# Experts' down weights moved from SBUF to DRAM, beside the up weights

## The chip, the cores and the metric

The kernel runs on one core of a Trainium2 chip. Its time is the device time of one execution in microseconds (us); a kernel is given by the median of its runs.

## The reference

8192 tokens (32 sequences of 256) of 128 channels pass through three stages in float32: half a mixture of experts, a retention block, and the same half mixture again.

```python
x = x + 0.5 * ffn(layernorm(x))
x = x + retention(layernorm(x))
x = x + 0.5 * ffn(layernorm(x))

# ffn, xf = tokens x 128, HIDDEN = 512, 8 experts, top 2
shared = gelu(xf @ Wfc_s + bfc_s) @ Wproj_s + bproj_s
gate   = normalised top-2 of softmax(xf @ Wr)
routed = sum_e gate[:, e] * (gelu(xf @ Wfc[e] + bfc[e]) @ Wproj[e] + bproj[e])
ffn    = shared + routed
```

Both ffn stages use the same weights.

## The kernel before

**Jobs.** Each ffn (a "layer", 0 or 1) is cut into 56 jobs of 512 tokens: 16 shared jobs (numbers 0 to 15 of the layer) and then 40 routed jobs, 20 for either half of the tokens. A routed job holds tokens of one expert; the first, fifth, ninth and thirteenth job of a half are "pair" jobs, 256 tokens of one expert and 256 of another. The hidden size of 512 is four chunks. Each product is done three times in float32r, with values split into a rounded part (hi) and a remainder (lo): hi x hi, hi x lo, lo x hi. So a job has 12 matmuls of 512 columns (or 24 of 256) for the up product, 12 for the down product, and 8 transposes.

**Routing.** The tokens of a half are normalised, scored, and given slots (VectorE, `choose_and_place`; the second half's runs in small steps between the jobs, the last of them at job 19, line 740). GpSimd then scatters them to DRAM (`x_slots`) with 64 indirect DMAs (line 854). A half's routed jobs can start when its scatters are done. The results go to `y_slots` in DRAM, and are gathered from there by GpSimd (line 866) and added by VectorE.

**Order of a job on the engines.** TensorE, for job i: up(i), transposes for job i+1, transposes back of job i-2, down(i-1). ScalarE: `take_y`(i-2) (adds the down bias, frees the down bank of PSUM), `hidden`(i) (the gelus, line 504), `take_x`(i+1) (x_hi, line 479), `take_rows`(i-2) with the store to `y_slots` (line 533), and in the shared stage of layer 0 also `round_weights`. VectorE: x_lo (line 784), the update of x, the splits of the hidden values (lines 792, 794), then `split_weights`, routing steps or combines.

**Weights.** A weight "set" is what one expert's job needs: up hi and lo (512 + 512 values a partition), down hi and lo (as many), 4 up biases, 1 down bias. A pair job takes two sets, so a layer uses 48 and the kernel 96. In the shared stage of layer 0, during jobs 5 to 14, ScalarE rounds the weights of experts 1 to 8 (lines 448, 449) and VectorE forms the remainders (584, 585). The up parts go through a ring of two buffers (`up_out`, which are the `w_down` buffers) and are saved to DRAM (`up_rows`, line 240); `round_weights` of expert e waits for the save of expert e-2. SyncE issues all these saves, waits for them, and then goes on to the routed jobs. The down parts stay in SBUF for all nine experts (`down_hi`, `down_lo`).

For a routed job SyncE reads the expert's number from a table and loads its up set from DRAM into a ring of three (line 270), when the gelus of the set three before are done. It does so behind the load of the job's tokens (line 261), which waits for the half's scatters. ScalarE copies the down set from `down_hi`/`down_lo` into a ring of two, `w_down` (`place_down`, lines 492 and 493), between the second and the third gelu of a job, at places that `down_schedule` fixes.

Of the kernel before, what the change touches and what calls it, by code (L numbers as in the profile page):

```python
# [46 lines left out]
UP_SETS, STAGES = 3, 3  # L47
# [5 lines left out]
UP_ROW, UP_STRIDE = ROW + CH, ROW + 16  # L53
# [42 lines left out]
def down_schedule(jobs):  # L96

    users, slots, last = set_users(jobs), {}, -1
    for s, (job, i) in sorted(users.items()):
        free = users[s - 2][0]["n"] + 2 if s >= 2 else 0  # L100
        at = min(max(job["n"], free, last + (i > 0)), job["n"] + 1)
        assert at >= free
        slots.setdefault(at, []).append(s)
        last = at
    return slots


def ffn_programs(nc, m):
# [21 lines left out]
    users, down_slots = set_users(jobs), down_schedule(jobs)  # L130

    x, up_shared, down_hi, down_lo, ident = m["x"], m["up_shared"], m["down_hi"], m["down_lo"], m["ident"][:]
# [6 lines left out]
    w_up = [sb(f"w_up{i}", [P, UP_ROW], F32R) for i in range(UP_SETS)]  # L139
    w_down = [sb(f"w_down{i}", [P, 2, HID], F32R) for i in range(2)]  # L140
    up_out = w_down
# [6 lines left out]
    def up_parts(s):  # L148

        return w_up[s % UP_SETS][:, 0:HID], w_up[s % UP_SETS][:, HID:ROW]  # L150
# [6 lines left out]
    bias_up = [w_up[i][:, ROW:UP_ROW].bitcast(F32) for i in range(UP_SETS)]  # L157
    bias_down = [sb(f"bias_down{i}", [P, 1]) for i in range(2)]
# [12 lines left out]
    up_saved, bias_saved = [sem(f"up_saved{i}") for i in range(2)], sem("bias_saved")  # L171
# [9 lines left out]
    up_ready, down_ready = [sem(f"up_ready{i}") for i in range(UP_SETS)], sem("down_ready")  # L181
# [12 lines left out]
    def up_weights_at(s):  # L194

        return 16 * (s // UP_SETS + 1)
# [15 lines left out]
    def sync_load(sp):  # L212
# [13 lines left out]
        sp.dma_start(m["up_rows"][:, 1:, ROW:UP_ROW], biases[:, 1:, 0:CH]).then_inc(bias_saved, 16)  # L226
# [7 lines left out]
        for i in range(2):  # L234
            sp.wait_ge(up_saved[i], 16 * (NE // 2))
# [27 lines left out]
    def place_up(sp, job):  # L263

        sp.wait_ge(table_done, 2 * job["layer"] + job["half"] + 1)
        for at, s in enumerate(job["sets"]):
            e = sp.value_load(table[0:1, job["entry"] + at:job["entry"] + at + 1], min_val=1, max_val=NE)
            if s >= UP_SETS:
                sp.wait_ge(gelu_done, CH * (users[s - UP_SETS][0]["n"] + 1))
            sp.dma_start(w_up[s % UP_SETS][:].bitcast(F32), m["up_rows"][:, ds(e, 1), 0:UP_ROW].squeeze(1)).then_inc(up_ready[s % UP_SETS], 16)  # L270

    def sync_jobs(sp, layer):
        for job in of_layer[layer]:
            if job["routed"]:
                load_job(sp, job)
                place_up(sp, job)
# [79 lines left out]
    def tensor_jobs(pe, layer):  # L356
# [11 lines left out]
        def up(job):  # L368
            n = job["n"]
            pe.wait_ge(x_lo_done, n + 1)  # L370
            for s in job["sets"]:
                pe.wait_ge(up_ready[s % UP_SETS], up_weights_at(s))
# [13 lines left out]
        def down(job):  # L386
# [57 lines left out]
    def round_weights(act, e):  # L444
        act.wait_ge(loaded_w[e % STAGES], 32 * (e // STAGES + 1))
        if e > 2:
            act.wait_ge(up_saved[e % 2], 16 * ((e - 1) // 2))
        act.activation((up_out[e % 2] if e else up_shared)[:, 0, :], stage[e % STAGES][:, 0:HID], ACT.Copy)
        act.activation(down_hi[:, e, :], stage[e % STAGES][:, HID:], ACT.Copy).then_inc(w_hi_done, 1)
# [22 lines left out]
    def scalar_jobs(act, layer):  # L472
# [8 lines left out]
        def place_down(s):  # L481

            job, at = users[s]
            act.wait_ge(table_done, 2 * layer + job["half"] + 1)
            if layer == 0:
                act.wait_ge(w_lo_done, EX)
                act.wait_ge(up_saved[s % 2], 16 * (NE // 2))
            e = act.value_load(table[0:1, job["entry"] + at:job["entry"] + at + 1], min_val=1, max_val=NE)
            if s >= 2:
                act.wait_ge(y_taken, users[s - 2][0]["n"] + 1)  # L490
            for i, part in enumerate((down_hi, down_lo)):
                act.activation(w_down[s % 2][:, i, :], part[:, ds(e, 1), :].squeeze(1), ACT.Copy)
            act.activation(bias_down[s % 2][:], biases[:, ds(e, 1), CH:CH + 1].squeeze(1), ACT.Copy).then_inc(down_ready, 1)

        def hidden(job):
            n = job["n"]
            bias = [bias_up[s % UP_SETS][:] for s in job["sets"]] or [biases[:, 0, 0:CH]]
            for c in range(CH):
# [7 lines left out]
                if c == 1:  # L506
                    for s in down_slots.get(n, ()):
                        if users[s][0]["layer"] == layer:
                            place_down(s)

        def take_y(job):
            n = job["n"]
            act.wait_ge(down_half, 2 * n + 2)
            if job["routed"]:
                act.wait_ge(down_ready, job["sets"][-1] + 1)
            if not job["first"]:
                act.wait_ge(y_turned, n)
            bias = [bias_down[s % 2][:] for s in job["sets"]] or [biases[:, 0, CH:CH + 1]]
# [1198 lines left out]
```

## Time and profile before

| | |
|---|---|
| median of 3 runs | 1550.24 us (1550.23 to 1550.53) |
| the profiled execution | 1547.58 us |
| its span, first to last instruction | 1545.8 us |
| TensorE busy | 1326.0 us, 86% of the span |
| VectorE busy | 1092.5 us, 71% |
| ScalarE busy | 1003.2 us, 65% |
| GpSimd busy | 930.4 us, 60% |
| moved by DMA | 224.53 MB, 145 GB/s over the span |

PE is TensorE, PEld its weight load, DVE VectorE, ACT ScalarE, POOL GpSimd, and SPq and ACTq the sequencers' own queues that issue DMAs. Numbers after L are lines of the kernel. A number in square brackets at the end of a timeline row is the idle time of the engine before it and what ended it; in a row of a group, "x96 | 60.7, 632" is the count, the busy us and the mean ns of one. Layer 0 runs from the start to about 474 us, the retention from there to about 1003 us, layer 1 to about 1458 us, and the last gathers to the end.

### The profile page before, as it was taken

What the parts mean: (1) busy time and instruction counts of PE and PEld (TensorE: products, weight loads), DVE (VectorE), ACT (ScalarE), POOL (GpSimd) and SP (SyncE); (2) the same over time, 40 slices, a digit from 0 to 9 for tenths busy, and PEclk for the clock granted to TensorE, in tenths of its full rate; (3) what the DMA queues carried; (4) which work ended last, traced back from release to release, by engine and by line L of the source; (5) the groups of instructions that cost most, each with busy time, mean ns of one, the idle gap of its engine ahead of it and who ended that gap; (6) DMA issues with size and microseconds to landing.
All of it is one profiled execution on the core that took longest, in us unless ns stands there. A gap on an engine that the chain in (4) does not pass through costs nothing.

```text
span 1545.8 us, 31133 instructions
## 1 busy us (share of the span) xinstructions
PE 1326.0 (86%) x10776; PEld 1027.1 (66%) x10776; DVE 1092.5 (71%) x2304; ACT 1003.2 (65%) x1846; POOL 930.4 (60%) x744
## 2 busy tenths in 40 slices
PE   5798899989994999999999999778999997999600
PEld 5576778878883666666666666466887786888500
DVE  6777886657884888888878787477777765688622
ACT  1476578868882777777777777416656786788500
POOL 2388418744672588878555555525871588266576
PEclk9999999999996899999999999858999999999955
DMA  9614357756763554545344443000114675677522
GB/s 288 168 46 169 123 162 212 213 170 185 216 207 99 178 173 142 168 150 160 138 138 138 138 140 136 1 1 25 40 44 147 189 232 150 190 217 216 148 80 75
DMA packets 204988, 224.53 MB, mean 145 GB/s; under 512 B 17824, under 2 KB 159520, under 8 KB 204832
## 3 DMA queue, kind: packets, MB, share of 16 engines
q1 hardware_dynamic: 146208, 167.98, 35.4%
q0 software_dynamic: 16384, 33.59, 7.2%
q10 hardware_dynamic: 42240, 20.98, 4.6%
q8 instruction: 86, 1.41, 0.4%
q14 instruction: 70, 0.57, 0.1%
HBM read 132.29 MB, written 90.19 MB: 144 GB/s over the span
## 4 chain that ended last, share of the span: by engine, by line
PE 39%; POOL 13%; issue 8%; DVE 4%; ACT 2%; DMA 1%; ACTq 0%; SPq 0%; POOLq 0%; DVEq 0%
POOL x_slots L854 9%; PE psum L1035 7%; PE psum L1054 6%; PE psum L1069 6%; POOL ring L866 2%; PE psum L1109 2%; PE psum L1006 2%; PE psum L1080 1%; PE psum L1101 1%; PE psum L381 1%; PE psum L383 1%; PE psum L382 1%; PE psum L1007 1%; PE psum L1008 1%; PE psum L400 1%
## 5 line engine op out<-in xcount | busy, mean ns | idle before, releaser
L866 POOL DMA_INDIRECT ring<-y_slots,slot x256 | 276.6, 1081 | 177.8 <-DMA y_slots<-ffn_y_rows 67.5
L794 DVE TENSOR_TENSOR ffn_h_lo<-ffn_h,ffn_h_hi 128x1024 fp32r<-128x1024 f32 x224 | 274.5, 1225 | 7.8
L854 POOL DMA_INDIRECT x_slots<-ffn_xn_late,slot x128 | 160.3, 1252 | 131.1 <-DVE slot L740 92.7
L504 ACT ACTIVATE ffn_h<-psum,ffn_w_up 128x512 f32<-128x512 f32 (+1 forms) x384 | 214.9, 616 | 21.2 <-PE psum L383 16.9
L854 POOL DMA_INDIRECT x_slots<-xn_early,slot x128 | 151.2, 1182 | 90.3 <-DVE slot L740 53.6
L1464 POOL TENSOR_TENSOR ret_ssum<-ret_ssum,ret_power 128x32 f32<-128x32 f32 x32 | 174.3, 5447 | 42.9 <-DVE ret_ssum L1372 42.7
L784 DVE TENSOR_TENSOR ffn_x_lo<-psum,ffn_x_hi 128x512 fp32r<-128x512 f32 x112 | 77.1, 689 | 166.4 <-ACT ffn_x_hi L479 165.9
L1204 ACT ACTIVATE ret_absed<-ret_masked 128x1536 f32<-128x1536 f32 x128 | 190.0, 1484 | 1.5 <-PE psum L1069 0.4
L1348 DVE TENSOR_TENSOR ret_masked<-psum,ret_mask 128x512 f32<-128x512 f32 x256 | 174.2, 681 | 21.9 <-PE psum L1035 17.7
L1198 ACT ACTIVATE ret_masked<-psum 128x256 f32<-128x256 f32 x256 | 96.9, 380 | 104.3 <-DVE ret_masked L1348 103.8
L792 DVE CAST ffn_h_hi<-ffn_h 128x1024 fp32r<-128x1024 f32 x224 | 154.7, 691 | 4.1 <-PE psum L402 3.8
L381 PE MATMUL psum<-ffn_x_hi,ffn_w_up 128*128 128x512 f32 (+1 forms) x384 | 140.2, 365 | 15.5 <-DVE ffn_x_lo L784 13.2
L400 PE MATMUL psum<-ffn_h_hi,ffn_w_down 128*128 128x512 f32 (+1 forms) x384 | 144.3, 376 | 0.9 <-issue 0.8
L776 DVE SCALAR_TENSOR_TENSOR x<-ring,gate,x 128x128 f32<-128x128 f32 x256 | 87.3, 351 | 78.4 <-DMA ring<-y_slots,slot 65.4
L402 PE MATMUL psum<-ffn_h_hi,ffn_w_down 128*128 128x512 f32 (+1 forms) x384 | 137.5, 358 | 0.0
L401 PE MATMUL psum<-ffn_h_lo,ffn_w_down 128*128 128x512 f32 (+1 forms) x384 | 137.0, 357 | 0.0
L382 PE MATMUL psum<-ffn_x_lo,ffn_w_up 128*128 128x512 f32 (+1 forms) x384 | 136.9, 356 | 0.0
L383 PE MATMUL psum<-ffn_x_hi,ffn_w_up 128*128 128x512 f32 (+1 forms) x384 | 136.9, 356 | 0.0
L1035 PE MATMUL psum<-ret_qk 32*128 32x128 f32 (+1 forms) x1024 | 127.8, 328 | 8.2 <-ACT ret_masked L1198 4.6
L1035 PEld LDWEIGHTS psum<-ret_qk 32*128 32x128 f32 x1024 | 77.4, 186 | 54.0 <-issue 33.1
L504 ACT ACTIVATE ffn_h<-psum,biases 128x512 f32<-128x512 f32 x128 | 83.7, 688 | 45.3 <-PE psum L383 43.5
L1069 PE MATMUL psum<-ret_absed,ret_pick 128*32 128x256 f32 (+1 forms) x2048 | 109.6, 332 | 0.0
(176 smaller groups left out, 3084.6 us busy)
## 6 DMA issues: line engine op xcount, KB each, us to landing
ffn_w_up<-up_rows SPq DMA_DIRECT2D x96, 514.0 KB, 4.1
qk_copies<-ret_parts SPq DMA_DIRECT2D x128, 256.0 KB
ret_qk<-qk_copies SPq DMA_DIRECT2D x32, 1024.0 KB
ffn_xj<-x_slots SPq DMA_DIRECT2D x80, 256.0 KB, 4.3
y_slots<-ffn_y_rows ACTq DMA_DIRECT2D x80, 256.0 KB
x_slots<-ffn_y_rows SPq DMA_DIRECT2D x40, 256.0 KB, 4.1
up_rows<-ffn_w_down SPq DMA_DIRECT2D x8, 512.0 KB, 4.1
ring<-y_slots,slot POOLq DMA_INDIRECT x256, 3.0
```

Source lines behind the costliest of these rows:

```text
L381: pe.matmul(bank, hi, x_hi[:, cols], start=True, stop=False)
L400: pe.matmul(y_ps[:, cols], hi, a_hi, start=(c == 0 and cols.start == 0), stop=False)
L504: last = act.activation(to[:, cols], up_ps[c % UP_RING][:, cols], ACT.Gelu_apprx_tanh, bias=added[:, c:c + 1])
L792: dve.tensor_copy(h_hi[s][:], buf[:]).then_inc(hi_done, 1)
L794: dve.tensor_tensor(h_lo[s][:], buf[:], h_hi[s][:].bitcast(F32), ALU.subtract).then_inc(lo_done, 1)
L854: pool.indirect_dma_start(m["x_slot_rows"][half], slots_of(half, k), xn_rows(half * HALF + k // 2), None)\
L866: pool.indirect_dma_start(ring[:, k % G_RING, :], None, m["y_slot_rows"][half], slots_of(half, k % BLOCKS))\
L1035: last = pe.matmul(out, k, q, start=True, stop=True)
L1069: last = pe.matmul(a_ps[rows, j * P:SEQ], one, absed[r % A_RING][:, quarter, cols], start=(r == 0 and j == 0), stop=(r == QUADS - 1 and j ...
L1204: act.activation(absed[q % A_RING][:], masked[q][:], ACT.Abs).then_inc(abs_done, 1)
L1348: dve.tensor_tensor(masked[p // 2][:, heads, 0:2 * P], s_ps[:, p % 2, :, P:3 * P], mask[:].unsqueeze(1).to_broadcast([P, 2, 2 * P]), ALU.m ...
L1464: pool.tensor_tensor(ssum[:], ssum[:], power[:], ALU.pow).then_inc(root_done, 1)
```

## The change

Down parts and down bias of a set go to DRAM beside the up parts, in one row of 2053 values a partition. A set is one transfer of 8.2 KB a partition (before: 4.1 KB, and a copy on ScalarE), into a ring of five (before: three for up, two for down). A set's buffer is now freed when y of its job has been taken (before: the up buffer when its gelus were done, the down buffer when y was taken). The down parts of experts 1 to 8 are no longer kept in SBUF; a save holds up and down parts, 1 MB in place of 512 KB, still through two buffers. `down_schedule`, `place_down` and the waits on `down_ready` go.

```diff
-UP_SETS, STAGES = 3, 3
+SETS, STAGES = 5, 3
-UP_ROW, UP_STRIDE = ROW + CH, ROW + 16
+WHOLE = 2 * ROW
+SET_ROW, SET_STRIDE = WHOLE + CH + 1, WHOLE + 16
...
-    w_up = [sb(f"w_up{i}", [P, UP_ROW], F32R) for i in range(UP_SETS)]
-    w_down = [sb(f"w_down{i}", [P, 2, HID], F32R) for i in range(2)]
-    up_out = w_down
+    w_set = [sb(f"w_set{i}", [P, SET_ROW], F32R) for i in range(SETS)]
+    split_out = w_set[SETS - 2:]
...
+    def down_parts(s):
+
+        return w_set[s % SETS][:, ROW:ROW + HID], w_set[s % SETS][:, ROW + HID:WHOLE]
+
+    def split_parts(e):
+
+        if e == 0:
+            return [(both[:, 0, :], both[:, 1, :]) for both in (up_shared, down_shared)]
+        return [(split_out[e % 2][:, at:at + HID], split_out[e % 2][:, at + HID:at + ROW]) for at in (0, ROW)]
...
         sp.wait_ge(w_lo_done, e + 1)
-        sp.dma_start(m["up_rows"][:, e, 0:ROW], up_out[e % 2][:].rearrange("p i n -> p (i n)").bitcast(F32)).then_inc(up_saved[e % 2], 16)
+        sp.dma_start(m["set_rows"][:, e, 0:WHOLE], split_out[e % 2][:, 0:WHOLE].bitcast(F32)).then_inc(set_saved[e % 2], 16)
...
-            if s >= UP_SETS:
-                sp.wait_ge(gelu_done, CH * (users[s - UP_SETS][0]["n"] + 1))
-            sp.dma_start(w_up[s % UP_SETS][:].bitcast(F32), m["up_rows"][:, ds(e, 1), 0:UP_ROW].squeeze(1)).then_inc(up_ready[s % UP_SETS], 16)
+            if s >= SETS:
+                sp.wait_ge(y_taken, users[s - SETS][0]["n"] + 1)
+            sp.dma_start(w_set[s % SETS][:].bitcast(F32), m["set_rows"][:, ds(e, 1), 0:SET_ROW].squeeze(1)).then_inc(set_ready[s % SETS], 16)
...
         def down(job):
-            if job["routed"]:
-                pe.wait_ge(down_ready, job["sets"][-1] + 1)
-            weights = [(w_down[s % 2][:, 0, :], w_down[s % 2][:, 1, :]) for s in job["sets"]]\
-                or [(down_hi[:, 0, :], down_lo[:, 0, :])]
+            weights = [down_parts(s) for s in job["sets"]] or [(down_shared[:, 0, :], down_shared[:, 1, :])]
...
     def round_weights(act, e):
         act.wait_ge(loaded_w[e % STAGES], 32 * (e // STAGES + 1))
         if e > 2:
-            act.wait_ge(up_saved[e % 2], 16 * ((e - 1) // 2))
+            act.wait_ge(set_saved[e % 2], 16 * ((e - 1) // 2))
...
-        def place_down(s):
-            ...
-            for i, part in enumerate((down_hi, down_lo)):
-                act.activation(w_down[s % 2][:, i, :], part[:, ds(e, 1), :].squeeze(1), ACT.Copy)
-            act.activation(bias_down[s % 2][:], biases[:, ds(e, 1), CH:CH + 1].squeeze(1), ACT.Copy).then_inc(down_ready, 1)
```

## Rows read from the trace of the kernel before

**Rows 1.** The page: busy us, share of the span and instructions of each engine.

```profile
PE 1326.0 (86%) x10776; PEld 1027.1 (66%) x10776; DVE 1092.5 (71%) x2304; ACT 1003.2 (65%) x1846; POOL 930.4 (60%) x744
```

**Rows 2.** Windows: stretch, length, busy time and count by engine, clock, DMA share, GB/s.

```profile
0.00:40.00 40.00, 20.30 (x96) 19.75 (x96) 24.67 (x114) 7.10 (x11) 10.04 (x20) 1.00 1.01 290
200.00:322.00 122.00, 116.91 (x646) 98.08 (x646) 87.09 (x121) 100.61 (x204) 78.23 (x63) 1.00 0.64 187
333.00:465.00 132.00, 129.57 (x724) 109.14 (x724) 104.29 (x162) 112.47 (x229) 75.74 (x63) 1.00 0.68 203
...
1318.00:1446.00 128.00, 125.64 (x709) 106.49 (x708) 101.27 (x158) 109.01 (x223) 71.48 (x62) 1.00 0.71 209
```

**Rows 3.** Groups by line: ScalarE's copies of down weights and biases.

```profile
L492 ACT ACTIVATE ffn_w_down<-down_hi 128x512 fp32r x96 | 60.7, 632 | 5.6 <-issue 2.9
L492 ACT ACTIVATE ffn_w_down<-down_lo 128x512 fp32r x96 | 59.5, 620 | 0.0
...
L493 ACT ACTIVATE ffn_bias_down<-biases 128x1 f32 x96 | 18.3, 191 | 0.0
```

**Rows 4.** Waits: who waited for whom, total us, times, longest.

```profile
POOL x_slots L854 <- DVE slot L740: 146.3, 4, 50.5
...
ACT ffn_w_down L448 <- DMA up_rows<-ffn_w_down: 16.2, 6, 4.1
...
PE psum L365 <- DMA ffn_xj<-x_slots: 13.4, 3, 7.6
```

**Rows 5.** Timeline of SyncE's queue in the shared stage: saves, first job, first sets.

```profile
149.77 25.31 SPq L240 DMA_DIRECT2D up_rows<-ffn_w_down  x4
177.42 0.38 SPq L261 DMA_DIRECT2D ffn_xj<-x_slots  x1
178.85 1.92 SPq L270 DMA_DIRECT2D ffn_w_up<-up_rows  x2
```

**Rows 6.** Timeline of ScalarE: first and last of six waits for a save.

```profile
118.55 0.63 ACT L448 ACTIVATE ffn_w_down<-ffn_stage_stage 128x512 fp32r<-128x512 f32 x1 [4.13 <-DMA up_rows<-ffn_w_down]
...
159.56 0.63 ACT L448 ACTIVATE ffn_w_down<-ffn_stage_stage 128x512 fp32r<-128x512 f32 x1 [0.65 <-DMA up_rows<-ffn_w_down]
```

**Rows 7.** Timeline of VectorE: waits in two jobs of the shared stage.

```profile
131.63 0.16 DVE L595 SCALAR_TENSOR_TENSOR shifted<-mv,rstd 128x4 f32<-128x4 f32 x1 [3.48 <-POOL rstd L832]
...
142.67 0.69 DVE L784 TENSOR_TENSOR ffn_x_lo<-psum,ffn_x_hi 128x512 fp32r<-128x512 f32 x1 [3.28 <-ACT ffn_x_hi L479]
```

**Rows 8.** Timeline of TensorE: the first routed job of either layer begins.

```profile
186.31 0.36 PE L381 MATMUL psum<-ffn_x_hi,ffn_w_up 128*128 128x256 f32 x1 [0.69 <-DMA ffn_w_up<-up_rows]
...
1169.82 0.36 PE L381 MATMUL psum<-ffn_x_hi,ffn_w_up 128*128 128x256 f32 x1 [1.40 <-DMA ffn_w_up<-up_rows]
```

**Rows 9.** Timeline of SyncE's queue where either second half's first sets are issued.

```profile
326.19 1.44 SPq L270 DMA_DIRECT2D ffn_w_up<-up_rows  x2
...
1310.24 1.44 SPq L270 DMA_DIRECT2D ffn_w_up<-up_rows  x2
```

**Rows 10.** Timeline of TensorE: first up product of either second half.

```profile
333.24 0.36 PE L381 MATMUL psum<-ffn_x_hi,ffn_w_up 128*128 128x256 f32 x1
...
1318.17 0.28 PE L381 MATMUL psum<-ffn_x_hi,ffn_w_up 128*128 128x256 f32 x1
```

**Rows 11.** The up weights' tile and the stores' queue: landing times; packets, MB, share.

```profile
DMA to landing us min/median/max: 3.2/4.1/5.7
...
q10 hardware_dynamic: 6864, 3.41, 12.6%
```

**Rows 12.** Windows: one microsecond in which loads of up weights fill the DMA engines.

```profile
1169.00:1170.00 1.00, 0.18 (x1) 0.22 (x2) 0.96 (x3) 0.14 (x1) 0.00 (x0) 1.00 1.03 391
```

**Rows 13.** Timeline of TensorE: a whole job's product after a pair job.

```profile
408.05 0.50 PE L381 MATMUL psum<-ffn_x_hi,ffn_w_up 128*128 128x512 f32 x1 [0.44 <-DVE ffn_x_lo L784]
```

**Rows 14.** Timeline of VectorE: the wait ahead of the second half's slots.

```profile
1184.15 0.69 DVE L784 TENSOR_TENSOR ffn_x_lo<-psum,ffn_x_hi 128x512 fp32r<-128x512 f32 x1 [3.60 <-ACT ffn_x_hi L479]
...
1191.84 0.69 DVE L784 TENSOR_TENSOR ffn_x_lo<-psum,ffn_x_hi 128x512 fp32r<-128x512 f32 x1 [0.17 <-ACT ffn_x_hi L479]
```

More of the change, by code:

```diff
@@ L93, in set_users @@
     return {s: (job, i) for job in jobs for i, s in enumerate(job["sets"])}
[L96 to L105, printed above, removed]
 def ffn_programs(nc, m):
@@ L156, in ffn_programs @@
     h_lo = [sb(f"h_lo{i}", [P, 2 * JOB], F32R) for i in range(2)]
-    bias_up = [w_up[i][:, ROW:UP_ROW].bitcast(F32) for i in range(UP_SETS)]
-    bias_down = [sb(f"bias_down{i}", [P, 1]) for i in range(2)]
+    bias_up = [w_set[i][:, WHOLE:WHOLE + CH].bitcast(F32) for i in range(SETS)]
+    bias_down = [w_set[i][:, WHOLE + CH:SET_ROW].bitcast(F32) for i in range(SETS)]
     y_sb, y_rows = xf[0], sb("y_rows", [P, SUB, P])
@@ L170, in ffn_programs @@
     w_hi_done, w_lo_done = sem("w_hi_done"), sem("w_lo_done")
-    up_saved, bias_saved = [sem(f"up_saved{i}") for i in range(2)], sem("bias_saved")
+    set_saved, bias_saved = [sem(f"set_saved{i}") for i in range(2)], sem("bias_saved")
     cleared, stored, preset = [sem(f"cleared{i}") for i in range(2)], sem("stored"), sem("preset")
@@ L180, in ffn_programs @@
     x_turned, x_hi_done, x_lo_done = sem("x_turned"), sem("x_hi_done"), sem("x_lo_done")
-    up_ready, down_ready = [sem(f"up_ready{i}") for i in range(UP_SETS)], sem("down_ready")
+    set_ready = [sem(f"set_ready{i}") for i in range(SETS)]
     up_done, gelu_done, hi_done, lo_done = sem("up_done"), sem("gelu_done"), sem("hi_done"), sem("lo_done")
@@ L261, in load_job, with place_set @@
         sp.dma_start(xj[ordinal % 2][:], rows_of(m["x_slots"], job)).then_inc(x_loaded[ordinal % 2], 16)
-    def place_up(sp, job):
+    def place_set(sp, job):
         sp.wait_ge(table_done, 2 * job["layer"] + job["half"] + 1)
@@ L275, in sync_jobs @@
                 load_job(sp, job)
-                place_up(sp, job)
+                place_set(sp, job)
     def sync_store(sp, half):
@@ L479, in take_x @@
             act.activation(x_hi[:], t_ps, ACT.Copy).then_inc(x_hi_done, 1)
-        def place_down(s):
[L483 to L490, printed above, removed]
-            for i, part in enumerate((down_hi, down_lo)):
-                act.activation(w_down[s % 2][:, i, :], part[:, ds(e, 1), :].squeeze(1), ACT.Copy)
-            act.activation(bias_down[s % 2][:], biases[:, ds(e, 1), CH:CH + 1].squeeze(1), ACT.Copy).then_inc(down_ready, 1)
         def hidden(job):
             n = job["n"]
-            bias = [bias_up[s % UP_SETS][:] for s in job["sets"]] or [biases[:, 0, 0:CH]]
+            bias = [bias_up[s % SETS] for s in job["sets"]] or [biases[:, 0, 0:CH]]
             for c in range(CH):
@@ L505, in hidden @@
                 last.then_inc(gelu_done, 1)
[L506 to L509, printed above, removed]
         def take_y(job):
@@ L513, in take_y @@
             act.wait_ge(down_half, 2 * n + 2)
-            if job["routed"]:
-                act.wait_ge(down_ready, job["sets"][-1] + 1)
             if not job["first"]:
                 act.wait_ge(y_turned, n)
-            bias = [bias_down[s % 2][:] for s in job["sets"]] or [biases[:, 0, CH:CH + 1]]
+            bias = [bias_down[s % SETS] for s in job["sets"]] or [biases[:, 0, CH:CH + 1]]
             for cols, added in zip(shares(job), bias):
@@ L546, in scalar_jobs @@
         take_y(mine[-2])
-        for s in down_slots.get(mine[-1]["n"] + 1, ()):
-            if users[s][0]["layer"] == layer:
-                place_down(s)
         if mine[-2]["routed"]:
@@ L1497, in build @@
 def build(nc, x, const, mask, decay, w_qk, b_qk, w_vg, b_vg, w_o, b_o, wfc_s, wproj_s, wr, wfc, wproj, biases,
-          x_slots, y_slots, up_rows, qk_copies, out):
+          x_slots, y_slots, set_rows, qk_copies, out):
     ctx = ExitStack()
```

33 lines of the change are left out of this document (17 added, 16 removed).

## The prediction

> **What bounds the kernel now.** I read the page first [rows 1]: TensorE is busy for 86% of the span, VectorE 71%, ScalarE 65%. An average settles nothing for a kernel of stages, so I read the windows next [rows 2]. The reader is to see two things there. In the second half of the routed jobs TensorE is busy for 129.6 of 132 us in layer 0 and 125.6 of 128 us in layer 1, so it sets the pace there, at 132 / 20 = 6.6 us a job. And the DMA engines are already busy for 0.64 to 0.71 of the time in the routed stages, with some 203 / 0.68 = 299 GB/s at full share.
>
> Then the waits [rows 4]. GpSimd waits 146 us for VectorE's slot numbers; the second half of a layer can't begin before its 64 scatters are done, and they can't begin before the slots, which VectorE works out between jobs 17 and 19. So the jobs up to number 19 are on the path; then GpSimd's scatters are; and jobs 20 to 35 run beside them with time to spare, since TensorE waits at the end of them for the first tokens of the second half (13.4 us in three waits, the longest 7.6) [rows 4]. Whatever the change gives or takes in jobs 20 to 35 is hidden by those waits, up to 7.6 us in the one layer and nearly 13.4 - 7.6 = 5.8 in the other. The second halves are on the path again, and in layer 1 the gathers of the tail follow them. The retention stage and the tail use nothing that the diff touches.
>
> **What the change removes.** ScalarE's copies: 96 sets with 632 + 620 + 191 ns each [rows 3], 1.44 us a set, 138 us of ScalarE in all. ScalarE is not the bound, so I look for the places where its lateness ends a wait on the path.
> - Ahead of the slots VectorE waits 3.60 us for ScalarE's x_hi [rows 14]. ScalarE comes to it after the gelus of the job, with the copy in their midst. Without it the last gelu would still wait for TensorE's last product, so I take 1.0 us off, between 0 and 1.44. At the next job the wait is only 0.17 us, so VectorE's own work binds and no more is to be had. In both layers: -2.0.
> - In the second halves TensorE waits 0.44 us for x_lo in the job after a pair job, where ScalarE copies two sets in a row [rows 13]; with the slower restart I count 0.55. Four pair jobs to a half: -2.2 a layer, -4.4. At least 4 x 0.44 = 1.8 a layer, at most a whole copy each, 4 x 1.44 = 5.8.
>
> Gains: -6.4.
>
> **What it adds.** Each set load and each save carries 512 KB more (524,288 bytes). What this takes I call u. The fastest microsecond filled with such loads shows 391 GB/s [rows 12], so u is at least 1.34 us; the saturated first window shows 290 / 1.01 = 287 GB/s, mostly in 512-byte rows [rows 2], so at most 1.83. Rows of 4 KB and more are nearer to the first: u = 1.5. Where must somebody wait for it?
> - The saves, layer 0 only. Before, ScalarE already waits six times, 16.2 us in all, for the save of two experts before [rows 4, 6]. Both rings, before and after, hold two experts, so every wait ends u later. Up to the third the delay is absorbed: VectorE waits for GpSimd's rstd at 131.63, 3.48 us long [rows 7], and saves of experts 2 and 3 leave when they did. After it, VectorE waits for ScalarE itself (142.67, 3.28 us) [rows 7], so each save leaves later because the one two before landed later. Following waits 4 to 8 in this way, VectorE's last split is 2u late: +3.0 (0 if all is absorbed, 3u at most).
> - The last save lands u later again before SyncE may issue the first routed job's tokens (177.42) and sets (178.85) [rows 5]: +1.5.
> - The first routed job is a pair job: two sets, one behind the other. TensorE already waits for the second one, 0.69 us in layer 0 and 1.40 us in layer 1 [rows 8]. So 2u falls whole on the path, twice: +3.0 and +3.0.
> - The second halves begin with a pair job too, and its sets are queued behind the tokens that wait for the scatters. The second of the two loads leaves at about 327.3 and 1311.3 [rows 9]; with the longest landing of 5.7 us [rows 11] they are there by 333.0 and 1317.0, and TensorE begins at 333.24 and 1318.17 [rows 10]. Slack 0.3 and 1.1, so 3.0 - 0.3 = +2.7 and 3.0 - 1.1 = +1.9.
>
> Costs: 11u - 1.4 = 15.1. The fit of the Trainium skill, DMA: Bandwidth & Descriptors, section Anatomy of one DMA, a fixed 2.0 us and then 436 GB/s, would make u an estimated 1.20 us and the net sum +5.4; the fastest row here shows 391 GB/s [rows 12], and the fit is given there for the GpSimd path.
>
> **What costs nothing, and its cover.** In the steady run a set is now asked for when y of the job four (or five) before is taken, two jobs ahead of its use: 2 x 6.6 = 13 us, against a landing of 4.1 [rows 11] plus u, or 3u for the second of a pair, 8.6. Behind this wait on SyncE stands only the next job's token load, which has a whole job to spare. The ring of three asked later, when the gelus of the job two before were done, so here the change has more lead than the old kernel. If the DMA engines fall behind by over 4 us this cover is gone (below). The products, the roundings and the splits are the same in number and shape; the down bias rides in the row (4 bytes more); the control instructions of the table look-up leave ScalarE.
>
> **The sum.** 15.1 - 6.4 = +8.7 us. The profiled execution took 1547.58 us for a span of 1545.8, so it would take 1556.3; the median of the three runs is 2.7 us above it, and 1550.24 + 8.7 = 1558.9. With u at its ends and the gains as taken: 11 x 1.34 - 1.4 - 6.4 = +6.9 and +12.3. With all bounds against me: 9u and the largest gains (2.9 + 11.6) give 10.7 - 14.5 = -3.8; 11 x 1.83 - 1.4 = 18.7 less the least gains, 3.6, gives +15.1; longer idle stretches at the starts could lower TensorE's granted clock for some microseconds on top, which I leave without a term.
>
> **The rivals.**
> - *The DMA engines become the bound.* 24 sets in a second half bring 24 x u = 32 to 44 us more DMA time, in 132 and 128 us. The share goes from 0.68 to 0.92 - 1.01 and from 0.71 to 0.96 - 1.05 [rows 2]. For it: at the upper end layer 1 can't be served in its time. Against it: the rows of a set are 8 KB, and [rows 12] is the better witness for those. From a share of 1.0 on it decides; at 1.05 it costs 128 x 0.05 = 6, and queueing just below 1 about as much in layer 0: +8.7 + 12 = 1571. Chance 0.14.
> - *The y stores starve.* A store of 256 KB takes 0.262 / (3.41 / (0.126 x 90)) = 0.87 us of the engines (the queue's share and MB over 90 us [rows 11]), in 512-byte rows on a queue of its own. If an engine serves the queues in turn, one row each, such a row waits for an 8 KB row each time; two sets in flight add up to 5 us to the store, and ScalarE's next y_rows copy waits for it. At an added 0.5 us in each of 40 jobs, +20: 1579. The Trainium skill, DMA: Bandwidth & Descriptors, section Queues, rings and completion order, says the engines go round robin by packet; what a packet holds here, the trace doesn't show. Against it: sets are now asked for early in a job and the store goes out late in it. Chance 0.04.
> - *Faster.* The starts turn out covered: the second set of a pair is not on the path because TensorE and SyncE have more slack there than the landing times say. It decides from 15.1 down to under 3.3 us of cost. With costs of 0 and the gains as taken: 1550.24 - 6.4 = 1543.8. Against it are the two waits for exactly this load [rows 8]. Chance 0.12.
> - *No difference.* u = 1.34, the saves absorbed and larger gains by ScalarE's freedom: costs of 10.7 against gains of 9 or more: 1550 to 1553. Chance 0.13.
>
> **How the numbers follow.** My forecast, +3.1 to +15 us, has 0.57, and its own range is 1553.4 to 1565. A measurement of this kernel can tell about 0.2%, 3.1 us, from no change. Slower by more: 0.57 + 0.14 + 0.04 = 0.75; within: 0.13; faster: 0.12. The range for 8 in 10 leaves out the starved stores, the upper part of the DMA bound and most of the faster case: 1549 to 1571.
>
> **What would show each step.** Six waits of ScalarE for a save, 16.2 + 6 x 1.5 = 25 us together; the first up product of a routed job at 186.3 + 7.5 = 194 in layer 0, with a wait for the set of 3 us or more, and a wait of 4.4 us in layer 1; new waits for the sets at both second halves; no copies, ScalarE at 1003 - 138 = 865 us; a DMA share of 0.92 to 1.0 in the second halves without further waits of TensorE for sets; the tail unchanged. The prediction is wrong if u is far from 1.5, if steady jobs lengthen (DMA bound), or if the jobs after pairs gain much more than 0.55 us each.

## The result, and the profile after

The changed kernel takes 1559.25 us (median of five runs, 1556.96 to 1562.62), against 1550.23 of the kernel before beside it. The ratio is 1.0064 (95%: 1.0047 to 1.0081): slower by 9.0 us. The prediction on record was 1558.9 us. The profiled execution itself took 1559.25 us with a span of 1557.5, which is 11.7 above both its numbers before; the terms below add up to that 11.7.

The page of the kernel after, busy time by engine, DMA share in 40 slices, the DMA total, and the queue of SyncE's transfers (packets, MB, share of 16 engines' span):

```profile
PE 1326.1 (85%) x10776; PEld 1031.6 (66%) x10776; DVE 1097.1 (70%) x2304; ACT 899.1 (58%) x1558; POOL 936.6 (60%) x744
...
DMA  9516569959982554545444443000117895999422
...
DMA packets 204980, 279.04 MB, mean 179 GB/s; under 512 B 17824, under 2 KB 159520, under 8 KB 191520
...
q1 hardware_dynamic: 146208, 222.56, 42.9%
```

The same two lines before:

```profile
DMA packets 204988, 224.53 MB, mean 145 GB/s; under 512 B 17824, under 2 KB 159520, under 8 KB 204832
...
q1 hardware_dynamic: 146208, 167.98, 35.4%
```

ScalarE lost its 288 copies and TensorE has the same work as in [rows 1]. Most DMA slices of the routed stages read 8 or 9. The windows say how near to full that is, columns as in [rows 2]:

```profile
345.00:475.00 130.00, 126.88 (x711) 108.19 (x710) 105.78 (x164) 85.72 (x155) 78.52 (x64) 1.00 0.89 290
1330.00:1458.00 128.00, 122.34 (x674) 104.08 (x673) 100.57 (x155) 80.10 (x145) 77.24 (x64) 0.99 0.89 291
```

A share of 0.89 against 0.68 and 0.71: busy, not full. Yet TensorE is busy for 122.3 of 128 us in layer 1, where nothing was taken from it. The waits say who is late:

```profile
ACT ffn_y_rows L507 <- DMA y_slots<-ffn_y_rows: 45.4, 26, 5.7
...
ACT ffn_w_set L444 <- DMA set_rows<-ffn_w_set: 19.4, 6, 5.3
PE psum L379 <- ACT ffn_h L486: 16.4, 13, 4.0
...
PE psum L379 <- DMA ffn_w_set<-set_rows: 8.7, 4, 3.3
```

The rows before that answer two of these, and TensorE's waits for x_lo before and after:

```profile
ACT ffn_y_rows L531 <- DMA y_slots<-ffn_y_rows: 3.6, 6, 1.0
...
PE psum L381 <- DVE ffn_x_lo L784: 29.4, 28, 5.5
...
PE psum L379 <- DVE ffn_x_lo L757: 19.8, 10, 5.5
```

ScalarE waits 45.4 us in 26 places for its own store of `y_rows` (before: 3.6 us in 6), because there is one such buffer and the store of the job before hasn't landed. TensorE waits for a set only four times, at the starts of the four halves. The four starts in TensorE's timeline, against [rows 8] and [rows 10]:

```profile
192.36 0.55 PE L379 MATMUL psum<-ffn_x_hi,ffn_w_set 128*128 128x256 f32 x1 [3.02 <-DMA ffn_w_set<-set_rows]
...
342.16 0.36 PE L379 MATMUL psum<-ffn_x_hi,ffn_w_set 128*128 128x256 f32 x1 [1.09 <-DMA ffn_w_set<-set_rows]
...
1176.95 0.36 PE L379 MATMUL psum<-ffn_x_hi,ffn_w_set 128*128 128x256 f32 x1 [3.32 <-DMA ffn_w_set<-set_rows]
...
1325.44 0.36 PE L379 MATMUL psum<-ffn_x_hi,ffn_w_set 128*128 128x256 f32 x1 [1.28 <-DMA ffn_w_set<-set_rows]
```

And SyncE's queue ahead of the first of them, against [rows 5]; the tokens leave 4.2 us later:

```profile
151.56 26.42 SPq L238 DMA_DIRECT2D set_rows<-ffn_w_set  x4
181.58 0.38 SPq L259 DMA_DIRECT2D ffn_xj<-x_slots  x1
183.00 1.49 SPq L268 DMA_DIRECT2D ffn_w_set<-set_rows  x2
```

The worst single place is near the end of layer 1, here in the timeline of ScalarE, SyncE and TensorE:

```profile
1437.13 0.34 SPq L268 DMA_DIRECT2D ffn_w_set<-set_rows  x1
1437.57 12.44 SPq L281 DMA_DIRECT2D out<-x  x7
...
1439.13 0.37 ACTq L509 DMA_DIRECT2D y_slots<-ffn_y_rows  x1
...
1448.80 0.60 ACT L507 ACTIVATE ffn_y_rows<-psum 128x512 f32<-128x512 f32 x1 [5.66 <-DMA y_slots<-ffn_y_rows]
...
1451.21 0.50 PE L379 MATMUL psum<-ffn_x_hi,ffn_w_set 128*128 128x512 f32 x1 [3.52 <-ACT ffn_h L486]
```

A 1 MB set and three finished tiles of output (256 KB each) are issued in the 2 us ahead of a 256 KB store, and three more tiles beside it. The next copy into the store's buffer starts only 9.7 us after the store's issue. ScalarE stands in front of the next `y_rows` copy, the gelus stand behind that, and TensorE stands behind the gelus. This is the chain by which a transfer that nobody computes with reaches TensorE.

**The shift, stage by stage.** Each number is one point of the traces, after minus before, and the step from the point ahead of it:

| point | before | after | shift | step | forecast step |
|---|---|---|---|---|---|
| first tokens issued, layer 0 | 177.42 | 181.58 | +4.2 | +4.2 | +4.5 |
| first routed product | 186.31 | 192.36 | +6.1 | +1.9 | +3.0 |
| slots of half 1 cast | 224.21 | 230.37 | +6.2 | +0.1 | -1.0 |
| tokens of half 1 issued | 325.03 | 332.84 | +7.8 | +1.6 | 0 |
| first product of half 1 | 333.24 | 342.16 | +8.9 | +1.1 | +2.7 |
| last y store, layer 0 | 473.81 | 480.57 | +6.8 | -2.2 | -2.2 |
| first routed product, layer 1 | 1169.82 | 1176.95 | +7.1 | +0.4 | +3.0 |
| slots of half 1 cast | 1207.58 | 1213.51 | +5.9 | -1.2 | -1.0 |
| sets of half 1 issued | 1310.24 | 1317.05 | +6.8 | +0.9 | 0 |
| first product of half 1 | 1318.17 | 1325.44 | +7.3 | +0.5 | +1.9 |
| last y store, layer 1 | 1457.94 | 1469.81 | +11.9 | +4.6 | -2.2 |
| end | 1545.8 | 1557.5 | +11.7 | -0.2 | 0 |

The +0.4 at layer 1's start is two things. The first tokens of layer 1 are issued at 1161.76 before and 1166.93 after, so the retention stage, which the change doesn't touch, gave 1.6 us back, and the step from those tokens to the first product is +2.0. That stretch of retention takes between 686.3 and 691.5 us over all traces here.

### The profile page after: what moved, and what is told of

Read it like the earlier page. It is cut to its first block, busy times and chain, and to the rows that moved or that the text cites. A ratio compares the mean times of both kernels' runs of the same rounds, so it can differ in the third digit from the quotient of the medians.

```text
span 1557.5 us, 30221 instructions
## 1 busy us (share of the span) xinstructions
PE 1326.1 (85%) x10776; PEld 1031.6 (66%) x10776; DVE 1097.1 (70%) x2304; ACT 899.1 (58%) x1558; POOL 936.6 (60%) x744
## 2 busy tenths in 40 slices
DMA packets 204980, 279.04 MB, mean 179 GB/s; under 512 B 17824, under 2 KB 159520, under 8 KB 191520
## 4 chain that ended last, share of the span: by engine, by line
PE 36%; POOL 12%; issue 8%; DMA 5%; DVE 3%; ACT 2%; SPq 0%; POOLq 0%; ACTq 0%; DVEq 0%
POOL x_slots L827 9%; PE psum L1008 7%; PE psum L1027 6%; PE psum L1042 6%; DMA y_slots<-ffn_y_rows 3%; PE psum L1082 2%; POOL ring L839 2%; PE psum L979 2%; PE psum L1053 1%; PE psum L1074 1%; DMA ffn_w_set<-set_rows 1%; PE psum L980 1%; PE psum L981 1%; PE psum L312 1%; DMA ring<-y_slots,slot 1%
## 5 line engine op out<-in xcount | busy, mean ns | idle before, releaser
L839 POOL DMA_INDIRECT ring<-y_slots,slot x256 | 280.4, 1095 | 177.8 <-DMA y_slots<-ffn_y_rows 83.7
L486 ACT ACTIVATE ffn_h<-psum,ffn_w_set 128x512 f32<-128x512 f32 (+1 forms) x384 | 217.0, 624 | 28.4 <-PE psum L381 21.7
L379 PE MATMUL psum<-ffn_x_hi,ffn_w_set 128*128 128x512 f32 (+1 forms) x384 | 139.9, 364 | 21.6 <-ACT ffn_h L486 9.1
L395 PE MATMUL psum<-ffn_h_hi,ffn_w_set 128*128 128x512 f32 (+1 forms) x384 | 144.8, 377 | 0.0
L381 PE MATMUL psum<-ffn_x_hi,ffn_w_set 128*128 128x512 f32 (+1 forms) x384 | 137.9, 359 | 0.0
L397 PE MATMUL psum<-ffn_h_hi,ffn_w_set 128*128 128x512 f32 (+1 forms) x384 | 137.6, 358 | 0.0
L380 PE MATMUL psum<-ffn_x_lo,ffn_w_set 128*128 128x512 f32 (+1 forms) x384 | 137.6, 358 | 0.0
L396 PE MATMUL psum<-ffn_h_lo,ffn_w_set 128*128 128x512 f32 (+1 forms) x384 | 137.4, 358 | 0.0
L496 ACT ACTIVATE ffn_xf<-psum,ffn_w_set 128x512 f32<-128x512 f32 (+1 forms) x96 | 57.6, 617 | 129.1 <-PE psum L397 124.6
```

The source lines that it names most:

```text
L379: pe.matmul(bank, hi, x_hi[:, cols], start=True, stop=False)
L381: last = pe.matmul(bank, lo, x_hi[:, cols], start=False, stop=True)
L395: pe.matmul(y_ps[:, cols], hi, a_hi, start=(c == 0 and cols.start == 0), stop=False)
L486: last = act.activation(to[:, cols], up_ps[c % UP_RING][:, cols], ACT.Gelu_apprx_tanh, bias=added[:, c:c + 1])
L839: pool.indirect_dma_start(ring[:, k % G_RING, :], None, m["y_slot_rows"][half], slots_of(half, k % BLOCKS))\
```

## The experiments

Runs e1 to e4, e5 to e8 and e9 to e12 each shared a chip and the runs of the kernel before (1551.0 us there). All but e7 and e8 are edits of the changed kernel.

**e1: a second `y_rows` buffer.** A store then has a whole job more to land.

```diff
-    y_sb, y_rows = xf[0], sb("y_rows", [P, SUB, P])
+    y_sb, y_rows = xf[0], [sb(f"y_rows{i}", [P, SUB, P]) for i in range(2)]
...
-                act.wait_ge(y_stored, 16 * job["ordinal"])
+                act.wait_ge(y_stored[par], 16 * (job["ordinal"] // 2))
```

> The changed kernel with two y_rows buffers in turn, each with its own semaphore, so that ScalarE's copy of a job waits for the store of the job before the last and not of the last. If the waits for the y stores (45.4 us of ScalarE in the changed kernel, 3.6 before) hold up the second halves, the second half of layer 1, which took 4.6 us longer where 2.2 less was forecast, gets most of that back: about 5 us off, 1554 (1551 to 1556). If those waits are beside the path: no difference, 1559, and the waits gone all the same. If the DMA engines' load itself is the bound, the waits turn up elsewhere (TensorE for sets or tokens) and the time stays.

Measured: 1554.67 us, ratio 1.0024 (1.0014 to 1.0034). ScalarE's waits for the store are gone, and the window of layer 1 shows TensorE full beside a DMA share that is higher than before:

```profile
1330.00:1458.00 128.00, 127.97 (x721) 109.87 (x720) 104.71 (x163) 86.70 (x158) 81.76 (x64) 1.00 0.92 301
```

So the DMA engines don't bound the second half; the waits for the one buffer lengthened it.

**e2: sets ahead of the tokens.** SyncE issues the first job's two sets before it waits for the scatters, in all halves but the very first.

```diff
+                if ahead_of_tokens(job):
+                    place_set(sp, job)
                 load_job(sp, job)
-                place_set(sp, job)
+                if not ahead_of_tokens(job):
+                    place_set(sp, job)
```

> The changed kernel, with the sets of the first job of a half issued ahead of its tokens, so that they don't wait for the scatters (both halves of layer 1, second half of layer 0). If the two sets of the pair job are on the path as the prediction has it, TensorE's waits of 3.3, 1.1 and 1.3 us for sets go and the time falls by about 5.7 us: 1553.5 (1551 to 1556). If another load or the DMA engines' total work binds at the starts, the tokens come later instead and the time stays within 2 us of 1559.

Measured: 1550.58 us, ratio 1.0000 (0.9986 to 1.0014), a gain of 8.7 us, where 5.7 was expected. In SyncE's timeline the sets of the second half's first job (the last two of the three issues in the first row, at 1294.56 and 1300.49) leave 19 and 13 us ahead of the tokens that they used to follow:

```profile
1289.94 10.89 SPq L268 DMA_DIRECT2D ffn_w_set<-set_rows  x3
1313.31 0.93 SPq L259 DMA_DIRECT2D ffn_xj<-x_slots  x2
```

TensorE's waits for sets are gone at three of the four starts: 1.09 + 3.32 + 1.28 = 5.7 us. ScalarE's waits for `y_rows` stay (50.9 us in 27), so this is a loss of its own. The other two pairs of runs agree on the size: e11 is 9.8 us below e1, and e12 8.7 below e3. The mean of the four traces with this order, against the five of whole loads without it (after, e1, e3, e9, e10), says where it is: from the first tokens to the first product 1.9 and 1.9 us less in the second halves and 3.5 less at layer 1's start, and from there to the slots 1.2 less, because TensorE's clock, which fell there in three of those five, stays at its upper level (see the second stretch below). That is 8.5 us, so the order is worth more than the waits for sets that it ends.

**e3: three buffers to save from**, where the rounding of an expert waits for the save of three before.

```diff
-    split_out = w_set[SETS - 2:]
+    split_out = w_set[SETS - 3:]
...
-        if e > 2:
-            act.wait_ge(set_saved[e % 2], 16 * ((e - 1) // 2))
+        if e > 3:
+            act.wait_ge(set_saved[e % 3], 16 * ((e - 1) // 3))
```

> The changed kernel with three buffers for the saves in place of two, so that ScalarE's rounding of expert e waits for the save of e-3. The prediction has the larger saves cost 2u = 3.0 us in this chain; the waits of the old kernel (16.2 us) are in the same chain, so more than that can go: about 5 us off, 1554 (1551 to 1557), ScalarE's waits for saves from 19.4 to under 3 us. If GpSimd's pace (rstd between the scatters) hides them, nothing or at most 1 us.

Measured: 1555.4 us, ratio 1.0029 (1.0013 to 1.0046), inside the first range. No wait for a save is left, and the first tokens leave at 175.19, earlier than in either kernel:

```profile
175.19 0.38 SPq L259 DMA_DIRECT2D ffn_xj<-x_slots  x1
176.62 1.49 SPq L268 DMA_DIRECT2D ffn_w_set<-set_rows  x2
```

So the saves through two buffers cost 181.58 - 175.19 = 6.4 us here, against 177.42 - 175.19 = 2.2 us before the change, if one takes e3's time as that of a kernel without such waits.

**e4: the copies again.** The old copies of down weights and bias run on ScalarE beside the new loads, into spare buffers; their results aren't used.

```diff
+                if c == 1:
+                    for s in job["sets"]:
...
+                        for i in range(2):
+                            act.activation(spare[s % 2][:, i, :], down_shared[:, i, :], ACT.Copy)
+                        act.activation(spare_bias[s % 2][:], biases[:, 0, CH:CH + 1], ACT.Copy)
```

> The changed kernel with the copies put back as load: after the second gelu of each job, for each of its sets, ScalarE copies 2 x 128x512 and 128x1 into spare buffers that nobody reads. By the prediction's gains the time rises by 6.4 us: 1565.6 (1563 to 1568), half of it in the jobs after pair jobs. If ScalarE's freedom was worth nothing: 1559. If the freedom also covers the waits for the y stores: more than 8 us, 1567 to 1575.

Measured: 1570.63 us (1564.5 to 1579.8), ratio 1.0139 (1.0111 to 1.0168). The copies were on the path, then, and taking them off was worth something. The size falls into the third case of the expectation, but not by its reason, for the waits for the stores don't grow. The waits of TensorE and ScalarE:

```profile
PE psum L380 <- DVE ffn_x_lo L764: 33.3, 26, 5.5
...
ACT ffn_y_rows L514 <- DMA y_slots<-ffn_y_rows: 22.3, 18, 2.9
...
PE psum L380 <- ACT ffn_h L487: 15.2, 12, 3.9
```

TensorE's waits for x_lo are 33.3 us in 26, as before the change (29.4 in 28), and 19.8 in 10 in the changed kernel. And the waits for `y_rows` fall by half: a ScalarE that is late anyway waits less for the store. Both copies of a pair stand in its own job here, where `down_schedule` could move one to the next job, so the 11.4 us are not exactly the price of the old ones.

**e5: half loads.** From the sixth set of each layer on, a load carries the up part alone, so that the down weights and the biases of those sets are stale and part of the computation is changed.

```diff
+            cols = SET_ROW if s < SETS or 48 <= s < 48 + SETS else ROW
-            sp.dma_start(w_set[s % SETS][:].bitcast(F32), m["set_rows"][:, ds(e, 1), 0:SET_ROW].squeeze(1)).then_inc(set_ready[s % SETS], 16)
+            sp.dma_start(w_set[s % SETS][:, 0:cols].bitcast(F32), m["set_rows"][:, ds(e, 1), 0:cols].squeeze(1)).then_inc(set_ready[s % SETS], 16)
```

> Each routed set's load carries only its up part (1024 of 2059 columns, 512 KB as before the change) except the first five of each layer, so the down weights and both biases of the later sets are whatever the buffer held: the computation is changed, the instructions of every compute engine are not. Saves, first loads and the ring stay as they are in the changed kernel. Theory A (the down halves of the loads fill the DMA engines in the second halves of both expert stages, and what waits there are the stores of y_rows and the sets of the first job behind the turn): ScalarE's waits for the y_rows stores fall from 45 to 10 us or less, the second half of layer 1 falls from 143 us to 138 or less, up(36) starts 1 to 1.5 us sooner in both layers (its set loads are small too), and the time falls from 1559.3 to 1549 to 1553. Theory B (the second half of layer 1 is longer for another reason, such as the clock or the ring's order of release): the second half of layer 1 stays above 141 us and the time stays above 1555.

Measured: 1551.94 us, ratio 1.0007 (0.9994 to 1.0021). Theory A: the first products of the second halves come 0.8 and 1.2 us sooner after the slots, the second half of layer 1 takes 136 us from its first product to its last store, and the waits for the store are

```profile
ACT ffn_y_rows L508 <- DMA y_slots<-ffn_y_rows: 6.0, 8, 1.9
```

**e6: all three mendings** of e1, e2 and e3.

> All three mendings of e1, e2 and e3 in the changed kernel: two y_rows buffers, the first sets of a half issued ahead of its tokens (not in the first half of layer 0), three buffers to save from. Theory A (they mend three separate losses): they add up, 1559.3 - 4.6 - 8.7 - 3.9 = 1542, faster than before the change by 0.5%. Theory B (e1 and e2 mend the same loss, the load on the DMA engines around the second halves): only the larger of the two counts beside e3, 1559.3 - 8.7 - 3.9 = 1547, 0.2% faster than before or no difference.

Measured: 1539.72 us (1537.2 to 1543.9), ratio 0.9929 (0.9912 to 0.9947). This version beats both kernels, by 0.71% and 1.25%; theory A. It is 2 us below the sum, which is inside its interval.

**e7 and e8: the kernel before, with e2's edit, and with e1's and e2's.** Would the old layout gain as much from them?

> The kernel before the change with e2's order alone: a half's first sets (512 KB each) issued ahead of its tokens. It has waits of its own there: first use of an up set at 1318.17 after an issue at 1310.24, and 1.40 us at 1169.82. Theory A (e2's 8.7 us in the changed kernel were mostly the cost of whole sets arriving late): little is to be had here, 1 to 3 us, so 1547 to 1549. Theory B (the order is wrong by itself, whatever the size of a set): about as much as e2, 6 to 9 us, so 1541 to 1544, and the change has not lost its time there.

> The kernel before the change with e1's and e2's edits (two y_rows buffers, first sets ahead of the tokens). Its ScalarE waited only 3.6 us for y_rows stores, so the second buffer should be worth 1 us or less: theory A gives 1546 to 1548, which against e6 says that the change with its order mended is some 3 to 5 us ahead of the old layout with the same mending. Theory B (both edits pay whatever the layout): 1538 to 1542, and the change costs its 6 to 9 us in a mended kernel as well.

Measured: e7 1550.07 us, ratio 0.9993 (0.9981 to 1.0004); e8 1548.43 us, ratio 0.9987 (0.9975 to 0.9999). Both lie 0.4 to 1.1 us above theory A's range and far from theory B's. e7 is not clear of no change, and e8 gains 2.7 us (0.2 to 3.9 by its interval): with 512 KB loads the order and the one `y_rows` buffer together cost at most 4 us.

**e9: the changed kernel once more**, beside the last three.

> The changed kernel, unaltered, as a measure for the three runs beside it and for how far one stretch varies from execution to execution. Stretches are told from the slots' cast to the last y_rows store of a layer: 249.6 and 250.4 us before the change, 250.2 and 256.3 after, 252.2 and 252.3 in e3, which differs from the changed kernel in nothing behind the first stage. Theory A (the loss belongs to layer 1's second half, where stores of finished tiles join): layer 1 again 4 us or more longer than layer 0. Theory B (both layers lose alike and single executions scatter by some 3 us): layer 0 and layer 1 within 3 us of each other, both at 250 to 255. Time 1557 to 1561 by both.

Measured: 1560.99 us, ratio 1.0074 (1.0047 to 1.0101). From the slots to the last store layer 0 took 253.4 us and layer 1 251.6: theory B. Both layers lose alike, and the 4.6 us of layer 1 in the first trace were in part that execution's own.

**e10: a set as two transfers**, rows of 4 KB one behind the other in place of 8.2 KB.

```diff
+            for a, b in ((0, ROW), (ROW, SET_ROW)):
+                sp.dma_start(w_set[s % SETS][:, a:b].bitcast(F32), m["set_rows"][:, ds(e, 1), a:b].squeeze(1)).then_inc(set_ready[s % SETS], 16)
```

> A set as two transfers (1024 columns, 4 KB per partition, and 1035 columns) instead of one of 8.2 KB per partition, on the same queue one behind the other; same bytes, same release. Theory A (a y_rows store is late for the bytes of set loads that are under way with it): ScalarE's waits for y_rows stores stay at 35 us or more and the time within 3 us of the changed kernel. Theory B (it is late for the length of a set's rows, which hold a DMA engine twice as long at a turn): the waits fall to 20 us or less, the longest y_rows store from 9.0 to under 7 us, and the time by 3 us or more, towards e1's.

Measured: 1559.94 us, ratio 1.0061 (1.0041 to 1.0081). Theory A:

```profile
ACT ffn_y_rows L508 <- DMA y_slots<-ffn_y_rows: 44.8, 27, 3.8
```

It isn't whether a set has rows of 8 or of 4 KB that holds the store up, but the bytes under way with it (e5). The Trainium skill, DMA: Bandwidth & Descriptors, section SWDGE vs HWDGE vs iDMA, gives at most 4096 B as the preferred size of a packet, at whose end an engine changes to another queue; were a row of 8.2 KB served as two such packets, e10 would change nothing. The profile doesn't count it so: it has 204980 - 191520 = 13460 packets of 8 KB and more after, and 204988 - 204832 = 156 before, so each row of the 96 sets and 8 saves (104 x 128 = 13312) is one packet to it. The prediction overlooked this line of the page when it said that the trace doesn't show what a packet holds. At what point an engine changes to another queue no run here shows.

**e11 and e12: e1 with e2, and e2 with e3.**

> e1 and e2 together, without e3. e6 held all three and was 19.5 us faster than the changed kernel, where the sum of the three alone is 17.2. Theory A (they add): 1559.3 - 4.6 - 8.7 = 1546. Theory B (e1 and e2 mend the same loss, and what e6 has beyond that comes from the pair of order and third buffer): 1549 to 1551.

> e2 and e3 together, with the one y_rows buffer of the changed kernel. Theory A (all three add): 1559.3 - 8.7 - 3.9 = 1546.7, and e6's 1539.7 is then 7 us below it by the second y_rows buffer. Theory B (the second buffer is worth nothing once the order is mended): 1540 to 1542, as e6. ScalarE's waits for y_rows stores stay at 40 to 50 us by both.

Measured: e11 1544.9 us, ratio 0.9961 (0.9947 to 0.9974); e12 1546.72 us, from 1535.0 to 1549.7, ratio 0.9968 (0.9950 to 0.9986). Theory A in both, by the medians: the three losses add. For e12 the spread of its runs reaches into theory B's range.

**One stretch over all runs.** From the first product of a second half to its last y store, where TensorE sets the pace, single traces agree well enough to be compared:

| kernels | layer 0 | layer 1 |
|---|---|---|
| before, e7, e8 | 140.6, 141.1, 140.3 | 139.8, 140.3, 140.1 |
| whole loads, one `y_rows`: after, e9, e3, e10, e2, e12 | 138.4, 141.0, 140.4, 140.0, 142.5, 138.9 | 144.4, 138.7, 140.8, 138.8, 139.7, 139.4 |
| whole loads, two `y_rows`: e1, e6, e11 | 135.4, 135.5, 135.4 | 136.3, 136.2, 136.3 |
| half loads, one `y_rows`: e5 | 135.4 | 136.1 |
| copies again, one `y_rows`: e4 | 144.3 | 145.2 |

The reader is to see four things. Where stores are hardly waited for, a half takes 135.4 and 136.2 us, within 0.3 us, with whole loads or with half ones. Before, it took 140.7 and 140.1 in the mean: the copies cost 5.3 and 3.8 us a half. With whole loads and one buffer the mean is 140.2 and 140.3, so the late stores take back 4.8 and 4.1, nearly all or all that was won, and scatter the single values over 4 to 6 us. And e4, with copies and late stores, has both: 144.8.

What the copies cost TensorE is only in part a wait. The second halves before and in e1, and TensorE's waits for x_lo in those of before (e1 has none):

```profile
333.24:473.81 140.57, 135.95 (x752) 113.69 (x752) 110.67 (x179) 116.53 (x235) 77.42 (x64) 1.00 0.66 195
1318.17:1457.94 139.77, 135.19 (x753) 113.51 (x751) 110.05 (x172) 116.07 (x235) 74.59 (x64) 1.00 0.68 200
...
342.57:477.97 135.40, 133.17 (x752) 113.99 (x752) 110.18 (x177) 89.65 (x162) 81.52 (x64) 1.00 0.87 287
1328.51:1464.82 136.31, 134.06 (x752) 114.31 (x752) 110.00 (x170) 89.72 (x162) 81.76 (x64) 1.00 0.89 292
...
PE psum L381 <- DVE ffn_x_lo L784: 2.3, 5, 0.5
PE psum L381 <- DVE ffn_x_lo L784: 2.4, 5, 0.6
```

The waits of 2.3 and 2.4 us are gone, and beside them TensorE's busy time for the same products is 2.8 and 1.1 us less at the same clock. The view models the ends of matmuls, so small delays can stand in busy time; which ones, it doesn't show.

**A second stretch: from a first routed product to the slots, and the clock.** Of the twenty such stretches in the ten traces of the changed kernel and its edits (without e4), seven have a granted clock of 1.00 in their first 5 us and take 36.5 us (36.47 to 36.55). Twelve have 0.66 to 0.71 there, a mix of the two levels, and take 37.8 to 38.1; one, in e10, has 0.50, the lower level throughout, and takes 39.3. The six before (with e7 and e8) have 1.00 and take 37.7 to 37.9. Both layers of the changed kernel:

```profile
192.36:197.36 5.00, 5.00 (x30) 5.00 (x31) 0.26 (x1) 2.73 (x7) 0.00 (x0) 0.67 0.89 338
1176.95:1181.95 5.00, 5.00 (x38) 4.78 (x39) 0.40 (x1) 3.52 (x9) 0.00 (x0) 1.00 1.00 380
```

So without the copies this stretch is 1.3 us shorter at the full clock, and a fall of the clock takes 1.5 us back. The thirteen falls stand behind waits of TensorE for a set of 2.1 to 3.7 us; behind three other such waits (1.72, 3.07 and 3.32 us) and in the four layers 1 that e2's order leaves without one the clock didn't fall.

## Why the prediction was right, and where not

The time and the sign were right: 1558.9 us on record, 1559.25 and (e9) 1560.99 measured. Underneath, the costs were forecast at +15.1 and the gains at -6.4. Reading the table of shifts, the costs at the starts and the saves came to 4.2 + 1.9 + 1.1 + 0.4 + 0.5 = +8.1 (with retention's -1.6 in the 0.4), the scatters to +2.5, the slots and second halves to 0.1 - 2.2 - 1.2 + 4.6 = +1.3, and the tail to -0.2. So the sum held because two errors cancelled, which was luck.

One of them is the price u itself, 1.5 us for 512 KB more. On the pages SyncE's queue q1 takes 0.429 x 1557.5 = 668 us of the 16 engines after and 0.354 x 1545.8 = 547 before, for 96 loads and 8 saves that are 512 KB larger: 121 / 104 = 1.16 us each, below the lower bound of 1.34. The bound came from the fastest microsecond of a whole core's traffic [rows 12], not from these rows alone. With 1.16 the share of the second halves comes out at 0.68 + 24 x 1.16 / 130 = 0.89, as measured, and in layer 1 at 0.71 + 24 x 1.16 / 128 = 0.93, against 0.89, and 0.92 in e1, where the stage isn't held up; 0.92 to 1.0 was forecast.

- **The saves** (+4.5 forecast, +4.2 measured): right in place and size; 3u with u = 1.16 would be 3.5. The six waits grew to 19.4 us, not to the 25 forecast; a buffer that is late moves the next request for it too, so the same lateness isn't paid six times. e3, where they are gone, confirms the place: the tokens leave 6.4 us sooner.
- **The first sets** (3.0 + 3.0 + 2.7 + 1.9 = 10.6 forecast, 1.9 + 0.4 + 1.1 + 0.5 = 3.9 measured): right in place, oversized. The waits at the two layers' starts grew from 0.69 and 1.40 to 3.02 and 3.32, by 2.3 and 1.9 us, against 2u = 3.0; two times 1.16 is 2.3. With retention's 1.6 taken out (behind the table) the step at layer 1 is +2.0 and the four together +5.5. At the second halves one assumed number failed: the longest landing of a steady load (5.7 us) was taken for that of the second load. The first of the two, issued at 326.19, landed in 4.1 us before, so there was more slack than the 0.3 and 1.1 us counted. Yet e2 and its pairs say that the order as a whole costs some 9 us, more than the waits show, a part of it by the clock.
- **The scatters** (0 forecast, +1.6 and +0.9 measured, from the slots to the tokens of half 1): a term that I left out. They were taken as hiding what goes on beside them, but they slow down with it: the 64 scatters take 102.5 and 102.4 us from the slots to the tokens, 100.8 and 101.5 before. The larger loads beside them (253 GB/s from 200 to 335 us, 187 before [rows 2]) are not the cause: e5 has 179 GB/s there and takes 102.8 in both layers, and e4, with whole loads and the copies, 100.6 and 99.0. It goes with the quicker jobs beside them; by which engine is open.
- **ScalarE's lateness ahead of the slots** (-1.0 twice forecast, +0.1 and -1.2 measured): right, at 1.3 us where the clock holds. In layer 0, after the wait of 3.02 us, the clock is 0.67 for the first 5 us, and that took the 1.3 back (the second stretch above). The same happened in layer 1 of e1, e3, e5 and e10. A lower clock behind longer waits stood in the prediction without a term; it costs 1.5 us a time.
- **The second halves** (-2.2 twice forecast, -2.2 and +4.6 measured, and in the mean of six traces -0.5 and +0.2): this is the step that failed, twice over. The waits for x_lo that I priced at four times 0.55 were well sized: 2.3 and 2.4 us a half went. But removing the copies is worth 5.3 and 3.8 us a half, because they also cost TensorE 2.8 and 1.1 us that stand in no wait; a price read from waits alone was too low by 3.0 and 1.4. (Of the 18 waits for x_lo that are gone in the whole kernel, 28 before and 10 after, ten were in the second halves.) And the rival "the y stores starve", at 0.04 and an extra 0.5 us a job for a total of +20, was at work beside the forecast, though not by its reason of row against row: it costs 4 to 5 us a half. What I held against it, that sets are asked for early in a job and the store goes out late in it, isn't enough at a DMA share of 0.89. Its other half, that an engine serves one row at a turn so that 8 KB rows are worse, is refuted by e10.
- **The DMA engines as the bound** (0.14): no. e1 keeps TensorE busy for 127.97 of 128 us at a share of 0.92.
- **ScalarE's busy time** (865 forecast, 899 measured): the groups of copies in [rows 3] add up to 138.5 us, but the page's busy time fell by 104.1. Instructions in a row overlap, and a sum of their durations counts the overlap twice:

```profile
342.21 0.63 ACT L492 ACTIVATE ffn_w_down<-down_hi 128x512 fp32r x1
342.75 0.61 ACT L492 ACTIVATE ffn_w_down<-down_lo 128x512 fp32r x1
```

The second copy starts 0.54 us behind the start of the first, which takes 0.63.

The change by itself is a loss of 9 to 10 us, but the loss isn't in the layout: with the same two edits it takes 1544.9 us (ratio 0.9961, 0.9947 to 0.9974) against 1548.43 (0.9987, 0.9975 to 0.9999): 0.26% less, with intervals that just fail to meet. With a third save buffer it takes 1539.7. e3's edit wasn't tried on the kernel before, which waits 16.2 us for its saves [rows 4], so how much of the last 5 us belongs to the layout is open.

## What to carry to other kernels

When work is moved from an engine to the DMA engines, list every other transfer that shares them and ask of each how much slack its buffer has: the one that suffered here was a small store with a single buffer, not the large load. Here a DMA share of 0.9 was harmless with a spare buffer and cost 0.2 us a job without one. And after such a change set the order of issue and the number of buffers anew before judging it; here that turned 0.6% slower into 0.7% faster.

## What was not expected of the hardware

- Where the first sets are loaded, the core's transfers reached 393 and 394 GB/s over 5 us each, the second at a share above 1:

```profile
185.00:190.00 5.00, 4.34 (x22) 3.26 (x21) 3.02 (x4) 2.12 (x4) 0.00 (x0) 0.96 0.97 393
190.00:195.00 5.00, 2.64 (x12) 2.67 (x13) 2.59 (x5) 0.90 (x3) 0.00 (x0) 0.73 1.07 394
```

- The median landing of a set went from 4.1 to 6.7 us for 512 KB more, 2.6 us and not the 1.2 to 1.8 of the bytes alone; next to it run token loads, stores and gathers.
- Over 120 to 200 us, where the waits for saves and the first set lie, the granted clock was 0.91 after (and in e9), a mix of the two levels, and 1.00 before the change; but e7, the same kernel up to there, has 0.94. From 190 to 195 us it was 0.73 (above). One such fall behind a wait cost 1.5 us, about half of the wait itself; what those before the first product cost, the runs don't isolate.
